# Four chained convolution and attention layers: bands of the last layer loaded one step sooner with additions ahead of column pairing, a loop written out, heads laid outside channels, products taken across images

## What was changed

Layer 0: the band's statistics get a step of their own, behind the copies of the next pair, and a semaphore of their own. Layer 1: the 20 blocks of a group (4 images x 5) are multiplied in runs of 7, 7 and 6 blocks instead of 4 runs of 5; in the linear attention the 128 partitions hold (head, channel) instead of (channel, head), in the copies, the mask, the division and the projection's weights. Layer 2: every band is written out, on all engines. Layer 3: a band is loaded and normalised three steps ahead instead of two, the addition of the first half stands ahead of the next column pairing, and for the first two bands the first halves of both are convolved before the second halves.

```diff
 # layer 0, DVE
-                if c == TILES - 1:
-                    last.then_inc(band_added, 1)
-                    dve.wait_ge(band_added, n * 2 + t // TILES + 1)
-                    for m in range(HALVES):
-                        last = nc.vector.bn_stats(st[u][:, m, :], xr[u][:, m, :])
                 last.then_inc(added, 1)
+
+            def measure(n, t):
+
+                u = place(t)[0]
+                dve.wait_ge(added, n * NT + t + 1)
+                for m in range(HALVES):
+                    last = nc.vector.bn_stats(st[u][:, m, :], xr[u][:, m, :])
+                last.then_inc(band_measured, 1)
...
                 if P - LAG < PT and (P >= LAG or not first):
                     copy_turned(n, P - LAG, first)
+                if P % BP == MEASURE_AT and (P > MEASURE_AT or not first):
+                    measure(n, (P - O_LAG - 1) // 2)
 # layer 1, grouped convolution
+        RUNS = ((0, 7), (7, 14), (14, 20))
+        NRUN = len(RUNS)
+        OF_ENGINE = ((0, 2), (1,))
...
-                    for b in range(B):
-
-                        pe.wait_ge(copied[b % 2][u], n * (B // 2))
+                    for r, (first, last_) in enumerate(RUNS):
+
+                        k = int(r not in OF_ENGINE[0])
+                        pe.wait_ge(copied[k][u], n * len(OF_ENGINE[k]))
                         for dx in range(K1):
                             for i, (w, x) in enumerate(((w_high, x_high), (w_high, x_low), (w_low, x_high))):
-                                last = nc.tensor.matmul(pa[:, u, b, 0:NBLK * WW].rearrange("p (k c) -> p k c", c=WW),
+                                blocks = x[u][:].rearrange("p b k c -> p (b k) c")
+                                last = nc.tensor.matmul(pa[:, u, r, 0:(last_ - first) * WW].rearrange("p (k c) -> p k c", c=WW),
                                                         lhsT=w[u][:, dx].rearrange("p o y -> p (o y)"),
-                                                        rhs=x[u][:, b, :, dx:dx + WW],
+                                                        rhs=blocks[:, first:last_, dx:dx + WW],
                                                         start=dx == 0 and i == 0, stop=dx == K1 - 1 and i == 2)
 # layer 1, linear attention (and the division, the mask and the weights likewise)
-            return bass.AP(tensor=one.tensor, offset=one.offset, ap=[[BLKPX, G8], [3 * GPX, TG], [1, (last - first) * WW]])
+            return bass.AP(tensor=one.tensor, offset=one.offset, ap=[[3 * GPX, TG], [BLKPX, G8], [1, (last - first) * WW]])
...
 # layer 2, PE, ACT and DVE; POOL likewise
-        def all_bands(eng, step):
-
-            def band(n, **end):
+        def all_bands(step):
+            for n in range(NB):
                 for t in range(TPB):
                     for j in range(NTAP):
-                        step(n, t, j, **end)
-            band(0, first=True)
-            with eng.Fori(1, NB - 1) as n:
-                band(n)
-            band(NB - 1, final=True)
+                        step(n, t, j, first=n == 0, final=n == NB - 1)
 # layer 3
+        def turn_of(g, m):
+
+            return m * 2 + g if g < 2 else g * HALVES + m
...
             for g in range(2):
                 load_rest(g)
+            load_band(2)
             for g in range(NG):
                 b, r = divmod(g, NBAND)
-                if g + 2 < NG:
-                    load_band(g + 2)
+                if g + 3 < NG:
+                    load_band(g + 3)
...
-            for g in range(NG):
+            convolve(0, 0)
+            convolve(1, 0, between=(0, 1), after=6)
+            convolve(0, 1)
+            convolve(1, 1)
+            for g in range(2, NG):
                 b, r = divmod(g, NBAND)
-                convolve(g, 0, between=(b, 1) if r == 0 and b else None)
-                if g == 0:
-                    for c in range(NTURN):
-                        turn(0, 1, c)
+                convolve(g, 0, between=(b, 1) if r == 0 else None)
                 convolve(g, 1, between=(b + 1, 0) if r == NBAND - 1 and b + 1 < B else None)
...
             for g in range(NG):
                 b, r = divmod(g, NBAND)
-                if g + 2 < NG:
-                    normalise(g + 2)
-                if r == 0:
+                if r == 0 and b:
                     round_w(b, 1)
+                if g + 3 < NG:
+                    normalise(g + 3)
...
             for g in range(NG):
                 b, r = divmod(g, NBAND)
-                if r == 0:
+                if r == 0 and b:
                     rest_of_w(b, 1)
+                if g == 0:
+                    add(1, 0)
+                elif g >= 2:
+                    add(g, 0)
+                if b + 1 < B and r == NBAND - 1:
+                    rest_of_w(b + 1, 0)
                 if g + 2 < NG:
                     pair_columns(g + 2)
                 if b + 1 < B and r in MIX_AT:
@@ -2391,9 +2416,6 @@
                     mix(b + 1, o, k)
                     if k == K3 - 1:
                         pair_weights(b + 1, o)
-                add(g, 0)
-                if b + 1 < B and r == NBAND - 1:
-                    rest_of_w(b + 1, 0)
                 add(g, 1)
```

More of the change, by code:

```diff
@@ L239, in window_attention @@
         normalised_x = sem("normalised_x")
-        band_added = sem("band_added")
+        band_measured = sem("band_measured")
         band_in = [sem(f"band_in{u}") for u in range(2)]
@@ L278, in window_attention @@
         MASKS_AT = 2
+        MEASURE_AT = 3
         def areas(x, h):
@@ L348, in store @@
                 sp.dma_start(of_band(x_out, g), xr[g % 2][:]).then_inc(out_stored[g % 2], 16)
+                sp.wait_ge(band_measured, g + 1)
                 sp.dma_start(stats[:, :, b, y // TR], st[g % 2][:]).then_inc(out_stored[g % 2], 16)
@@ L873, in grouped_conv @@
         ot = [sb(f"ot{u}", [PART, B, NBLK, WW]) for u in range(2)]
-        pa = ctx.enter_context(nc.psum_tensor("c_pa", [PART, 2, B, 512], F32))
+        RUNS = ((0, 7), (7, 14), (14, 20))
+        NRUN = len(RUNS)
+        OF_ENGINE = ((0, 2), (1,))
+        pa = ctx.enter_context(nc.psum_tensor("c_pa", [PART, 2, NRUN, 512], F32))
         consts_in = sem("consts_in")
@@ L896, in _ @@
                     for k in range(2):
-                        pool.wait_ge(copied[k][u], (n + 1) * (B // 2))
+                        pool.wait_ge(copied[k][u], (n + 1) * len(OF_ENGINE[k]))
                     for b in range(B):
@@ L957, in copy_products @@
             eng.wait_ge(stored[u], n * (STORES * 16))
-            for b in range(which, B, 2):
-                eng.wait_ge(product[u], n * B + b + 1)
-                copy(ot[u][:, b].rearrange("p k c -> p (k c)"), pa[:, u, b, 0:NBLK * WW]).then_inc(copied[which][u], 1)
+            for r in OF_ENGINE[which]:
+                first, last = RUNS[r]
+                eng.wait_ge(product[u], n * NRUN + r + 1)
+                copy(ot[u][:].rearrange("p b k c -> p (b k c)")[:, first * WW:last * WW], pa[:, u, r, 0:(last - first) * WW])\
+                    .then_inc(copied[which][u], 1)
         @block.scalar
@@ L967, in prepare @@
                 act.wait_ge(group_in[u], (n + 1) * (B * 16))
-                act.wait_ge(product[u], n * B)
+                act.wait_ge(product[u], n * NRUN)
                 nc.scalar.activation(x_high[u][:], xt[u][:], ACT.Copy).then_inc(x_high_ready, 1)
@@ L991, in prepare @@
                     .then_inc(weights_made, 1)
-                dve.wait_ge(product[u], n * B)
+                dve.wait_ge(product[u], n * NRUN)
                 flat = lambda t: t[:].rearrange("p b k c -> p (b k c)")
@@ L1305, in mask_sums @@
                 nc.vector.tensor_tensor(kvm[b % 2][:, st, 0:PART], pkv[:, 0:PART], hm[:], ALU.mult).then_inc(sums_masked, 1)
-                nc.vector.tensor_scalar(kvm[b % 2][:, st, PART:ONE], hm[:, 0:TG], pkv[:, PART:PART + 1], None, ALU.mult)\
+                nc.vector.tensor_scalar(kvm[b % 2][:, st, PART:ONE], hm[:].rearrange("p (g i) -> p g i", i=G8)[:, :, 0], pkv[:, PART:PART + 1], None, ALU.mult)\
                     .then_inc(sums_masked, 1)
@@ L1321, in divide @@
                     sub = slice(h * SPB, (h + 1) * SPB)
[L1322 to L1325, removed]
+                    last = nc.vector.tensor_tensor(attp[i % 2][:, sub].rearrange("p s (g i) -> p s g i", g=TG),
+                                                   ratios[:, h, :, 0:PART].rearrange("p s (g i) -> p s g i", g=TG),
+                                                   den[i % 2][:, sub].rearrange("p s (g o) -> p s g o", o=1)
+                                                   .to_broadcast([PART, SPB, TG, G8]), ALU.mult)
                 last.then_inc(attended, 1)
@@ L1363, in head_mask @@
 def head_mask():
-    h = np.arange(PART) % TG
+    h = np.arange(PART) // G8
     return (h[:, None] == h[None]).astype(np.float32)
-def head_channels():
-    return np.arange(ST * PART).reshape(ST, TG, G8).transpose(0, 2, 1).reshape(-1)
 K2 = 7
@@ L1689, in back @@
```

(63 more changed lines are left out.)

## The program it belongs to

```python
x = x + _L0_conv_ref(_gn(x), L0_conv_w_qkv, L0_conv_b_qkv)      # attention over 5x5 windows, 8 heads of 32 channels
x = x + _L1_conv_ref(_gn(x), L1_conv_w_qkv, ...)                # qkv, 5x5 depthwise and grouped 8x8 products,
                                                                # then linear attention over both scales
x = x + _L2_conv_ref(_gn(x), L2_conv_w_q, ...)                  # softmax over a 7x7 window in each channel
x = x + _L3_conv_ref(_gn(x), L3_conv_w1, ...)                   # 3x3 convolution with weights mixed for each image

# layer 2, for every pixel and channel
kwin = jnp.concatenate([kwin[:, :half] + rel_h, kwin[:, half:] + rel_w], axis=1)
attn = jax.nn.softmax(q[..., None] * kwin, axis=-1)             # 49 taps
out = jnp.sum(attn * vwin, axis=-1)

# layer 3
attn = jax.nn.softmax(logits / TEMP, axis=1)
agg_w = jnp.einsum('bko,kocij->bocij', attn, weight)            # four sets of weights, mixed
out = jax.vmap(conv1)(x, agg_w)
```

## Baseline

| | |
|---|---|
| time, median of 3 runs | 8428.79 us (8426.76 to 8437.21) |
| the profiled execution | 8444.72 us, its span 8443.0 us |
| PE busy (matmuls) | 7707.1 us, 91% |
| DVE busy | 5913.0 us, 70% |
| POOL busy | 4552.7 us, 54% |
| ACT busy | 3635.7 us, 43% |
| DMA | 596.62 MB, mean 71 GB/s |
| instructions | 158261 |

### One profiled run, no edit

The page is one execution under the profiler, slowest core; times in us unless marked ns, Lnnn a source line. Parts: engine busy times, 40 slices in busy tenths (PEclk is TensorE's granted clock), DMA queues, the critical chain, the costliest instruction groups (busy, mean ns, idle before and its releaser), DMA issues. The chain is left out here.

```text
span 8443.0 us, 158261 instructions
## 1 busy us (share of the span) xinstructions
PE 7707.1 (91%) x56994; PEld 6686.6 (79%) x56994; DVE 5913.0 (70%) x9237; ACT 3635.7 (43%) x7024; POOL 4552.7 (54%) x1996
## 2 busy tenths in 40 slices
PE   5999998899996997999999999999999999986778
PEld 4777776699995774788888888888888888886778
DVE  5666664344442555988889889898898988975444
ACT  3555554333331332454455545555455454542221
POOL 3555551033330000777787777877778777772222
PEclk9999998999998998999999999999999999998889
DMA  3111114855554552000000000000000000004332
GB/s 138 54 65 55 65 49 164 263 140 148 144 143 191 208 187 83 13 13 18 13 13 18 13 18 13 13 18 13 18 13 14 18 14 17 12 11 150 109 110 67
DMA packets 614058, 596.62 MB, mean 71 GB/s; under 512 B 461781, under 2 KB 479317, under 8 KB 608070
## 3 DMA queue, kind: packets, MB, share of 16 engines
q1 hardware_dynamic: 579014, 483.43, 19.3%
q0 software_dynamic: 33856, 96.69, 3.1%
q10 hardware_dynamic: 576, 8.39, 0.2%
HBM read 394.64 MB, written 193.76 MB: 70 GB/s over the span
## 5 line engine op out<-in xcount | busy, mean ns | idle before, releaser
L1822 POOL TENSOR_TENSOR e_ev<-e_se,e_v 128x2048 f32<-128x2048 f32 (+1 forms) x896 | 3308.0, 3713 | 937.8 <-ACT e_se L1785 937.8
L1785 ACT ACTIVATE e_se<-e_stage 128x512 f32<-128x512 f32 x3136 | 1867.7, 597 | 2072.0 <-PE e_stage L1652 2040.1
L1913 DVE SCALAR_TENSOR_TENSOR e_stage<-e_k,e_rl,e_qp 128x512 f32<-128x512 f32 x3136 | 2294.6, 744 | 329.7 <-ACT e_se L1785 298.4
L1659 PE MATMUL e_pv_sum<-e_ident,e_ev 128*128 128x128 f32 x12544 | 1871.5, 273 | 35.1 <-issue 34.7
L1659 PE MATMUL e_pe_sum<-e_ident,e_se 128*128 128x128 f32 x12544 | 1879.3, 272 | 12.3 <-ACT e_se L1785 12.2
L1659 PEld LDWEIGHTS e_pe_sum<-e_ident,e_se 128*128 128x128 f32 x12544 | 1557.2, 140 | 241.1 <-ACT e_se L1785 16.8
L1659 PEld LDWEIGHTS e_pv_sum<-e_ident,e_ev 128*128 128x128 f32 x12544 | 1484.5, 141 | 265.2 <-issue 212.4
L1652 PE MATMUL e_stage<-e_top,e_minus 128*128 128x512 f32 x3136 | 1508.6, 481 | 50.1 <-DVE e_stage L1913 45.4
L901 POOL DMA_DIRECT2D agg<-c_ot x384 | 334.7, 874 | 888.3 <-DVE c_ot L960 777.5
L401 POOL TENSOR_TENSOR a_pr<-a_pr,a_rden 128x480 f32<-128x480 f32 x512 | 494.8, 988 | 588.1 <-DVE a_rden L634 588.1
L1652 PEld LDWEIGHTS e_stage<-e_top,e_minus 128*128 128x128 f32 x3136 | 595.6, 190 | 106.7 <-DVE e_stage L1913 80.8
(11 more groups left out here) (170 smaller groups left out, 12122.9 us busy)
## 6 DMA issues: line engine op xcount, KB each, us to landing
qkv<-b_ot SPq DMA_DIRECT2D x120, 512.0 KB, 5.9
c_xt<-qkv SPq DMA_DIRECT2D x384, 160.0 KB, 3.8
agg<-c_ot POOLq DMA_DIRECT2D x384, 160.0 KB, 2.5
f_ws<-in_L_w_sets SPq DMA_DIRECT2D x32, 1152.0 KB, 8.0
a_xb<-in_x SPq DMA_DIRECT2D x24, 768.0 KB, 5.1
a_xr<-in_x SPq DMA_DIRECT2D x32, 512.0 KB, 3.8
x<-a_xr SPq DMA_DIRECT2D x32, 512.0 KB, 2.8
b_xc<-x SPq DMA_DIRECT2D x32, 512.0 KB, 6.2
```

Of the source, the lines that this page charges most:

```text
L1659: last = nc.tensor.matmul(acc[:, c * PART:(c + 1) * PART], lhsT=src[:, c * PART:(c + 1) * PART], rhs=ident[:], is_transpose=True, start=j ...
L1785: nc.scalar.activation(se[(t * K2 + o) % NSE][:, i], stage[:, bank_of(t, j), :], ACT.Exp)\
L1822: nc.gpsimd.tensor_tensor(split(ev[(t * NG2 + g) % NEV][:, 0:size]), split(se[(t * K2 + o) % NSE][:, i:i + size]), window(v[h], h, u, o, i ...
L1913: nc.vector.scalar_tensor_tensor(rows(stage[:, bank_of(t, j), :]), win, rl[:, h, o:o + 1], rows(qp[:]), ALU.add, ALU.mult).then_inc(multip ...
```

## Measured

The edit saved 3.7% of the run time.

The kernel after takes 8120.83 us (median of 4 runs, 8114.73 to 8129.05), against 8433.0 us (8426.76 to 8441.78) for the kernel before beside it: a ratio of 0.963, 95% interval 0.9613 to 0.9646. That is 312 us less, where 219 us were forecast. The profiled executions differ by 8443.0 - 8113.0 = 330 us of span, 18 us more than the medians; the table splits the 330 us by layer, from the first to the last matmul of each.

What follows compares the result with a forecast made beforehand. PE was taken to bound every layer touched, so a term counts only by shortening PE's work or waits. Terms 25 + 29 + 45 + 120 = 219 us gave 8210 us, range 8130 to 8300 us.

Steps and rivals of the forecast that it cites:

- Layer 3, forecast 120 us: Layer 3: bands a step sooner and additions first should end nearly all of PE's 121.1 us waits for additions; 120 us.
- a steadier clock: Layer 3: named with the first image's new order as part of the 120 us, with no size of its own.
- bands sooner: Layer 3: bands a step sooner, counted together with additions first towards ending PE's waits; 120 us for the layer.
- additions first: Layer 3: additions, each waiting behind a column pairing, go first; counted together with bands sooner in the 120 us.
- Layer 1's attention, forecast 0: Layer 1's linear attention: the copies keep their sizes, so no gain; 0 us.
- Layer 0, forecast 25 us: Layer 0: statistics moved behind the copy PE waits for; 31 band turns of 1.3 us, about 40 us, taken as 25.
- the discount of 15 us: Layer 0: some of the about 40 us was to return as later maxima, leaving 25 us.
- Grouped convolution, forecast 29 us: Layer 1's grouped convolution: fewer, wider matmuls cut a group from 9.05 to 8.75 us, times 96; 29 us.
- Layer 2, forecast 45 us: Layer 2: 14 loop ends of about 2.6 us give 37 us, with perhaps 10 more from cheaper waits; 45 us.
- cheaper waits without registers: Layer 2: waits without registers would be cheaper, bringing perhaps 10 us beside the loop ends' 37 us.
- The rival: Layer 2: written-out loop fed worse, 128 stalls of 2.6 us cost 333 us, time about 8588 us; given little, slower 0.04.

## Review

### Why the prediction was wrong

The direction and the mechanism of the largest term were right, the size was not: the kernel became 312 us faster (8433.0 to 8120.83 us), the forecast was 219 us, and the time lies below the range of 8130 to 8300 us. The main cause of the gain is the band of layer 3 that is loaded and normalised one step sooner, which opens a ring of waits (a band was loaded only behind an earlier band's last addition, and that band's additions stood behind the late load in turn) and with it keeps PE's clock up: with only that undone, the kernel after took 8230.85 us, 110 us more; with it undone together with the two orders that hide a late band (the additions ahead of the pairing, ACT's rounding of weights ahead of its next normalisation) it took 8312.15 us, 191 us more, and layer 3's convolution 801.6 us, against 804.0 us before and 609.0 us after. The time lies 9 us below the range, and either of the two largest misses, layer 3's 75 us or the 43 us of layer 1's attention, is enough to carry it out.

- **Layer 3, forecast 120 us, measured 195 us: the term that was mis-sized.** It was taken from one row, PE's 121.1 us of waits for additions. That row did vanish (9.6 us after, so 111.5 us). Two things were missing. First, the late band held up not only DVE. At the start of an image PE turns (transposes) the mixed weights, ACT rounds them and DVE takes their low part. ACT takes its work in order too, and before the change this rounding stood behind a normalisation that waited for the band; PE's waits for turned weights and mixing fell from 58.3 us (49.0 + 9.3) to 22.1 us, 36.2 us. With that order put back beside the other two, these waits were 48.8 us again and the convolution 47 us longer. Second, the clock: the same 4775 matmuls were busy for 623.1 us at a granted clock of 0.88 before and for 576.5 us at 0.97 after, 46.6 us. The forecast named a steadier clock and gave it nothing of its own. The parts are 111.5 + 36.2 + 46.6 = 194.3 us.
- **What a wait costs beside its length.** After a wait of 12.3 us that ends at 7819.3 us the matmuls of before start 0.21 us apart, at a granted clock of 0.50, the lower of the clock's two levels (1.2 GHz), and from about 7825 us 0.119 us apart, at 1.00, the upper (2.4 GHz):

```profile
7819.30 0.55 PE L2196 MATMUL f_pc<-f_x_high,f_w_high 128*128 128x256 f32 x1 [12.28 <-DVE f_xr L2372]
...
7820.08 0.41 PE L2196 MATMUL f_pc<-f_x_high,f_w_high 128*128 128x256 f32 x1
7820.30 0.41 PE L2196 MATMUL f_pc<-f_x_low,f_w_high 128*128 128x256 f32 x1
...
7828.03 0.28 PE L2196 MATMUL f_pc<-f_x_high,f_w_high 128*128 128x256 f32 x1
7828.15 0.28 PE L2196 MATMUL f_pc<-f_x_low,f_w_high 128*128 128x256 f32 x1
```

  The variants of layer 3 give the price: with the bands late alone PE was idle for 115 us of the convolution and busy for 597, with the additions put back as well for 143 and 612, with ACT's order too for 180 and 622, where the kernel after has 33 and 577 us. So each 3 to 4 us of waiting brought one more of busy time for the same matmuls. The idle time alone doesn't set the price: with the additions put back and the bands early PE was idle for 34 us, about as long as in the kernel after, and busy for 583. The Trainium skill, page "TensorE: Matmul & The Clock Gate", Part 1, says that the array runs at 1.2 GHz after being idle and at 2.4 GHz when busy, and its section "Wait — 56ns, not 53.3ns?" that a matmul's step while cold is its columns over 1.2 GHz; as an estimate from that page this is 213 ns for 256 columns, and the trace agrees (0.21 us).
- **Which part of layer 3's change carries it.** The forecast took "bands sooner" and "additions first" as one. They are not equal: with the additions put back behind the pairing, bands still early, the convolution took 616.8 us instead of 609.0; with the bands late and the additions first, 711.5 us; with the bands late and the additions behind, 754.2 us. The reason is the ring that the trace of before shows: last addition, store, load, normalise, pair, mix, last addition, 21.9 us a turn against PE's 17.1 us. The new orders help while the ring is closed: the additions first 43 us (754.2 to 711.5) and ACT's rounding first 47 us (801.6 to 754.2). Loading a step sooner opens the ring and brings another 103 us (711.5 to 609.0); with it the order of the additions is worth 8 us. ACT's order was not tried with the bands early.
- **Layer 1's attention, forecast 0, measured 43 us (33 to 44 us over the kernels with the same attention): the step that was left out.** The forecast looked at the size of the copies and not at their shape, nor at how many DMA engines carry them. Before, the copies' outermost dimension in memory was the 8 channels of a head, and while keys and values were loaded the DMA share was 0.53, at 205 GB/s; with 16 heads outermost it was 1.05 (packet times summed over 16 engines, so a little over 1 is full), at 301 GB/s (265 to 294 GB/s, also at 1.05, in other kernels with these copies). With each copy cut into two of 8 heads, which keeps every address, share and rate were 0.53 and 205 GB/s again, and the attention took 727.1 us, as before (726.2). So the size of the outermost dimension decides, and not the order of addresses. That it does so through the number of engines is not seen directly, as the trace has only their share in sum. The Trainium skill, page "DMA: Bandwidth & Descriptors", section "Why a DMA increments its semaphore by 16 and not by 1", states that a copy uses the largest number of engines up to 16 that divides the slowest dimension of both its patterns; by that rule it is 8 engines before and 16 after, and the trace agrees as far as it shows this (0.53, and then full).
- **Layer 0, forecast 25 us, measured 42 us.** The raw sum (31 turns of 1.3 us, 40 us) was right, the discount of 15 us was not: PE's idle time in the layer went from 42.4 to 2.1 us. The statistics now stand where DVE had time, and nothing came back. This is read from the two traces; no run undid it alone, and the same holds for the next two points.
- **Grouped convolution, forecast 29 us, measured 5 us.** The forecast drew a slope through two steps per matmul, 151 ns for 320 columns and 125 ns for 256. The second was the mean of a stretch at a clock of 0.92, with slow matmuls in it; at full clock 256 columns take 119 ns. Steps of 119 and 151 ns are in the proportion of the columns, near enough (0.46 and 0.47 ns a column), so wider matmuls save almost nothing: 871.3 us / 5758 = 151.3 ns before, 866.0 us / 4318 = 200.6 ns after for 426.7 columns on average, 0.47 ns a column both times. The Trainium skill, page "TensorE: Matmul & The Clock Gate", section "Wait — 56ns, not 53.3ns?", gives a fixed cost of about 2.5 ns a matmul at the full clock; as an estimate from that page, 15 matmuls fewer in each of 96 groups are 15 x 96 x 2.5 ns = 3.6 us, and the trace's 5.3 us is of that size. The page's whole step, columns over 2.4 GHz and the fixed cost, would be an estimated 136 ns for 320 columns, where the trace has 151.3 ns; here the measured step holds.
- **Layer 2, forecast 45 us, measured 39 us: close.** The loop's ends, 2.6 us each, are gone (34.7 us in 13 recorded waits without a releaser, none after); 4172.0 to 4133.3 us. The forecast had added 10 us for cheaper waits without registers, which no row of the trace had shown; they brought at most the remaining 4 us. The rival, that the written-out instructions would be fed worse, did not occur: PE's matmuls have no wait without a releaser left in the layer.

Left open is why the attention took between 682 and 693 us in kernels that share it; that spread of 11 us stays under the 33 us that the finding on it rests on.

### What to carry to other kernels

When a load is issued behind the store that ends a step, and the next step's end depends on that load, add up the whole ring: load, every engine's share, store. If it is longer than the bottleneck's own time for a step, the ring is the period, and one more step of lead takes it away. A better order inside the ring recovers a part (here 90 us, where the lead brought another 103); once the ring was open, the order of the additions was worth 8 us. Price a wait of TensorE at its length plus the slow matmuls after it, and look for the other in-order queues that stand behind the same late item. And read a copy's DMA share beside its size: a flat share near 0.5 under load, as the 0.53 here, is a reason to look at the outermost dimension of its pattern.

### What the hardware showed

- A DVE instruction that starts during a POOL instruction, both on SBUF tensors, can stand until POOL is through (both of its inputs in SBUF in the case seen). In the timeline of before POOL's subtraction starts at 7809.53 and takes 5.76 us, and the DVE addition that starts at 7809.90 takes 6.21 us, where the instructions of the same size ahead of it and behind it take 0.96 us:

```profile
7809.53 5.76 POOL L2153 TENSOR_TENSOR f_x_low<-f_xt,f_x_high 128x2560 fp32r<-128x2560 f32 x1 [13.32 <-ACT f_x_high L2229]
...
7808.91 0.96 DVE L2339 TENSOR_TENSOR f_mw<-f_mw 128x768 f32<-128x768 f32 x1
7809.90 6.21 DVE L2341 TENSOR_TENSOR f_mw<-f_mw 128x768 f32<-128x768 f32 x1
7816.15 0.96 DVE L2343 SCALAR_TENSOR_TENSOR f_mw<-f_mw 128x768 f32<-128x768 f32 x1
```

  The Trainium skill, page "SBUF — State Buffer", section "SBUF: two separate sides", says that the port pair that VectorE and GpSimd share is an exclusive lock, which one of them holds for its whole instruction while the other blocks; the trace agrees (0.96 us become 6.21, and POOL's instruction ends at 7815.29). The order of the additions decides who meets whom: with the additions behind the pairing, the pairing fell into POOL's time, two of its instructions took 3913 and 3666 ns on average instead of 1001 and 2554, and DVE's busy time in the convolution was 477 us instead of 357 us. The convolution was only 8 us longer: DVE had idle time to spend, and PE's idle time stayed at 34 us (33 in the kernel after).
- Writing the 16 heads as 8 x 2 evenly spaced steps in one pattern changed neither the DMA share (1.05) nor, clear of noise, the time (8127.62 us against 8120.83), where copies of 8 heads each brought the share down to 0.53. That the two dimensions were merged into one of 16 on the way is likely and not shown.
